# A transformer-like block on 8 cores: where the small tiles lie in SBUF

## The diff under test

Only the order of allocation changes. The tiles whose size in a partition is no multiple of 512 bytes are taken out of their places and allocated last. The other tiles keep their order. All names, shapes, instructions, orders, waits and transfers stay.

Sizes in a partition, by the constants of the kernel: wgate_hi and wgate_lo 64 bytes each, cols 164, rows 6,692, consts 1,128, minus_half 256, the others of the small ones 96 bytes and less, logits, best, place and gate_of 128, spread_raw 256. Ahead of wgate_hi ten tiles stand in both kernels (w0_hi to wt_all), all of them of sizes that are multiples of 512 bytes.

```diff
         out_w = sb("out_w", [P, 3, 4 * P], BF16)
         wt_all = sb("wt_all", [P, 2, P])
-        wgate_hi = sb("wgate_hi", [P, 2, E], F32R)
-        wgate_lo = sb("wgate_lo", [P, 2, E], F32R)
-        cols = sb("cols", [P, NCOLS])
         centre = sb("centre", [P, P])
-        rows = sb("rows", [P, NROWS])
-        consts = sb("consts", [P, NCONST])
...
         ident_own = sb("ident_own", [P, HALVES, P], BF16)
-        bias_sum = sb("bias_sum", [P, 4])
-        var = sb("var", [P, HALVES, 3 * T])
-        half = sb("half", [P, 3 * T])
-        minus_half = sb("minus_half", [P, P], BF16)
-        small = sb("small", [P, 3 * T + 2])
...
         xn = sb("xn", [P, HALVES, T, P])
+        picks = sb("picks", [P, HALVES, 2, T, 2, E])
+        gates = sb("gates", [P, HALVES, T, 2 * LO0])
+        gT = sb("gT", [P, HALVES, W], F32R)
...
         raw1 = sb("raw1", [P, W1_RING, W1_TILES * P])
+        wgate_hi = sb("wgate_hi", [P, 2, E], F32R)
+        wgate_lo = sb("wgate_lo", [P, 2, E], F32R)
+        cols = sb("cols", [P, NCOLS])
+        rows = sb("rows", [P, NROWS])
+        consts = sb("consts", [P, NCONST])
+        bias_sum = sb("bias_sum", [P, 4])
+        var = sb("var", [P, HALVES, 3 * T])
+        half = sb("half", [P, 3 * T])
+        minus_half = sb("minus_half", [P, P], BF16)
+        small = sb("small", [P, 3 * T + 2])
         stats = sb("stats", [P, HALVES, T, 6])
         mom = sb("mom", [P, HALVES, T, 2])
         rstd = sb("rstd", [P, HALVES, T])
         logits = sb("logits", [P, HALVES, T, E])
         best = sb("best", [P, HALVES, T, 8])
         place = sb("place", [P, HALVES, T, 8], mybir.dt.uint32)
-        picks = sb("picks", [P, HALVES, 2, T, 2, E])
         gate_of = sb("gate_of", [P, HALVES, T, E])
         last_gate = sb("last_gate", [P, HALVES, T])
         lean = sb("lean", [P, HALVES, 2, T, 2])
-        gates = sb("gates", [P, HALVES, T, 2 * LO0])
-        gT = sb("gT", [P, HALVES, W], F32R)
...
```

More of the change, by code:

```diff
@@ L274, in macaron @@
         ident_own = sb("ident_own", [P, HALVES, P], BF16)
-        bias_sum = sb("bias_sum", [P, 4])
-        var = sb("var", [P, HALVES, 3 * T])
-        half = sb("half", [P, 3 * T])
-        minus_half = sb("minus_half", [P, P], BF16)
-        small = sb("small", [P, 3 * T + 2])
-        neg_half, warm_in, warm_out = small[:, 0:3 * T], small[:, 3 * T:3 * T + 1], small[:, 3 * T + 1:3 * T + 2]
         x = sb("x", [P, TT, P])
@@ L289, in macaron @@
         xn = sb("xn", [P, HALVES, T, P])
[L290 to L295, removed]
         picks = sb("picks", [P, HALVES, 2, T, 2, E])
-        gate_of = sb("gate_of", [P, HALVES, T, E])
-        last_gate = sb("last_gate", [P, HALVES, T])
-        lean = sb("lean", [P, HALVES, 2, T, 2])
         gates = sb("gates", [P, HALVES, T, 2 * LO0])
@@ L310, in macaron @@
         y_buf = sb("y_buf", [P, 2, W])
-        spread_raw = sb("spread_raw", [LO0 + E, P], BF16)
         gw = sb("gw", [P, HALVES, 11, W])
@@ L316, in macaron @@
         scores_sum = sb("scores_sum", [P, HALVES, W])
-        astats = sb("astats", [P, HALVES, T, 6])
-        amom = sb("amom", [P, HALVES, T, 2])
-        arstd = sb("arstd", [P, HALVES, 3 * T])
         spk = sb("spk", [P, TT, 3 * P], BF16)
@@ L323, in macaron @@
         fired = sb("fired", [P, W], BF16)
-        square_sum = sb("square_sum", [P, HALVES, 3 * T])
         stage = gw[:, :, :, :].rearrange("p c a n -> p (c a n)")
@@ L329, in macaron @@
         raw1 = sb("raw1", [P, W1_RING, W1_TILES * P])
+        wgate_hi = sb("wgate_hi", [P, 2, E], F32R)
[8 more added lines that the diff above has]
+        small = sb("small", [P, 3 * T + 2])
+        stats = sb("stats", [P, HALVES, T, 6])
+        mom = sb("mom", [P, HALVES, T, 2])
+        rstd = sb("rstd", [P, HALVES, T])
+        logits = sb("logits", [P, HALVES, T, E])
+        best = sb("best", [P, HALVES, T, 8])
+        place = sb("place", [P, HALVES, T, 8], mybir.dt.uint32)
+        gate_of = sb("gate_of", [P, HALVES, T, E])
+        last_gate = sb("last_gate", [P, HALVES, T])
+        lean = sb("lean", [P, HALVES, 2, T, 2])
+        spread_raw = sb("spread_raw", [LO0 + E, P], BF16)
+        astats = sb("astats", [P, HALVES, T, 6])
+        amom = sb("amom", [P, HALVES, T, 2])
+        arstd = sb("arstd", [P, HALVES, 3 * T])
+        square_sum = sb("square_sum", [P, HALVES, 3 * T])
+        ident, head2 = consts[:, C_ID:C_ID + P], consts[:, C_HEAD:C_HEAD + P]
+        expert = consts[:, C_RANK:C_RANK + E]
+        own = consts[:, C_OWN:C_OWN + HALVES]
+        wgate = consts[:, C_GATE:C_HEAD].rearrange("p (m e) -> p m e", e=E)
+        neg_half, warm_in, warm_out = small[:, 0:3 * T], small[:, 3 * T:3 * T + 1], small[:, 3 * T + 1:3 * T + 2]
         def scan_rows(c):
```

## The program it belongs to

```python
x = x + 0.5 * L0_ffn(layernorm(x))       # 8 experts, top 2, 128 -> 176 -> 128, silu(gate) * up
x = x + L0_attn(layernorm(x))            # gated linear attention, a scan over 512 tokens
x = x + 0.5 * L0_ffn(layernorm(x))
x = x + 0.5 * L1_ffn(layernorm(x))       # 8 experts, top 2, 128 -> 512 -> 128, silu
x = x + L1_attn(layernorm(x))            # spiking attention, 16 heads
x = x + 0.5 * L1_ffn(layernorm(x))       # x: (4, 512, 128) fp32
```

## Where the time went without the edit

| | before |
|---|---|
| median of 3 runs | 196.03 us |
| profiled execution: time, span of its slowest core | 195.42 us, 193.6 us |
| TensorE matmuls | 188.0 us busy (97%), 1,542 of them |
| TensorE weight loads | 177.2 us (92%) |
| VectorE, ScalarE, GpSimd | 147.3 (76%), 95.2 (49%), 77.8 us (40%) |
| chain that ended last | PE 94%, DVE 2%, issue 1%, POOL 1% |
| ScalarE's wait for the first weights | 2.7 us |
| transfers | 9.20 MB in 5,383 packets |

### Its profile

The page is one execution under the profiler, slowest core; times in us unless marked ns, Lnnn a source line. Parts: engine busy times, 40 slices in busy tenths (PEclk is TensorE's granted clock), DMA queues, the critical chain, the costliest instruction groups (busy, mean ns, idle before and its releaser), DMA issues.

```text
span 193.6 us, 4360 instructions; the slowest of 8 cores (193.1 to 193.6 us)
## 1 busy us (share of the span) xinstructions
PE 188.0 (97%) x1542; PEld 177.2 (92%) x1542; DVE 147.3 (76%) x460; ACT 95.2 (49%) x265; POOL 77.8 (40%) x94
## 2 busy tenths in 40 slices
PE   7999999999999999999999999999999989999993
PEld 5889998999898999999999999999988777999992
DVE  1388777889698768958879867889878966667853
ACT  3265644640640343552467747657475421667550
POOL 5110594001031066947755854146441511254620
PEclk9999999999999999999999999999999999999999
DMA  5999633000000014442000000000000000000000
GB/s 113 191 317 314 237 108 112 2 0 0 3 2 3 0 36 132 107 110 59 0 0 3 0 0 3 2 2 3 0 0 3 0 0 5 0 0 2 3 0 27
DMA packets 5383, 9.20 MB, mean 48 GB/s; under 512 B 754, under 2 KB 2162, under 8 KB 5362
## 3 DMA queue, kind: packets, MB, share of 16 engines
q1 hardware_dynamic: 5074, 8.83, 16.1%
q10 hardware_dynamic: 288, 0.10, 0.2%
HBM read 8.80 MB, written 0.13 MB: 46 GB/s over the span
## 4 chain that ended last, share of the span: by engine, by line
PE 94%; DVE 2%; issue 1%; POOL 1%; ACT 0%; DVEq 0%; POOLq 0%
PE bank L411 89%; PE bank L1333 3%; PE bank L559 1%; PE bank L626 0%; DVE x_own L1366 0%; POOL rstd L460 0%; ACT gw L1077 0%; DVE x_own L1348 0%; PE bank L751 0%; PE bank L554 0%; PE bank L548 0%; DVE fired L1087 0%; DVE stats L501 0%; PE bank L769 0%; DVE x_own L1107 0%
## 5 line engine op out<-in xcount | busy, mean ns | idle before, releaser
L411 PE MATMUL bank<-xT_hi,w_hi 128*128 128x256 f32 x162 | 49.0, 302 | 0.0
L1265 ACT ACTIVATE hid<-bank,cols 128x256 f32<-128x256 f32 x96 | 38.6, 475 | 18.5 <-PE bank L411 18.3
L411 PE MATMUL bank<-xT_lo,w_hi 128*128 128x256 f32 x162 | 45.6, 281 | 0.0
L411 PE MATMUL bank<-xT_hi,w_lo 128*128 128x256 f32 x162 | 45.5, 281 | 0.0
L1284 POOL TENSOR_TENSOR h_lo<-hid,h_hi 128x512 fp32r<-128x512 f32 x21 | 30.8, 1467 | 35.5 <-DVE h_hi L1274 35.5
L411 PEld LDWEIGHTS bank<-xT_hi,w_hi 128*128 128x128 f32 x162 | 30.6, 189 | 0.2 <-issue 0.2
L411 PEld LDWEIGHTS bank<-xT_hi,w_lo 128*128 128x128 f32 x162 | 30.7, 190 | 0.0
L411 PEld LDWEIGHTS bank<-xT_lo,w_hi 128*128 128x128 f32 x162 | 30.5, 188 | 0.0
L411 PE MATMUL bank<-idle_rows 128*128 128x256 bf16 x209 | 28.6, 289 | 1.2 <-POOL idle_rows L1585 1.1
L1159 ACT ACTIVATE s_buf<-bank 128x256 f32<-128x256 f32 x44 | 16.9, 384 | 25.9 <-PE bank L411 25.6
L1274 DVE CAST h_hi<-hid 128x512 fp32r<-128x512 f32 x44 | 22.9, 528 | 7.7 <-PE bank L411 4.3
(11 more groups left out here) (184 smaller groups left out, 331.7 us busy)
## 6 DMA issues: line engine op xcount, KB each, us to landing
raw<-in_w SPq DMA_DIRECT2D x16, 256.0 KB, 3.0
rows<-in_rows SPq DMA_DIRECT2D x1, 836.5 KB, 10.1
gw<-in_w SPq DMA_DIRECT2D x1, 512.0 KB, 8.1
w_down<-in_w SPq DMA_DIRECT2D x1, 448.0 KB, 9.9
gw<-in_w SPq DMA_DIRECT2D x1, 384.0 KB, 7.6
gw<-in_wt SPq DMA_DIRECT2D x1, 320.0 KB, 9.1
x<-in_x SPq DMA_DIRECT2D x2, 128.0 KB, 3.2
gw<-in_w SPq DMA_DIRECT2D x2, 128.0 KB, 4.5
```

The costliest lines, as they stand in the source:

```text
L411: return nc.tensor.matmul(dst, lhsT, rhs, start=start, stop=stop)
L1265: nc.scalar.activation(half_of(hid[:, G % HIDS, :], k), half_of(UP[G % 2], k), ACT.Silu, bias=cols[:, t:t + 1]).then_inc(m_silu, 1)
```

## A guess before measuring

The prediction took TensorE's throughput to bound the kernel. At most 0.1 us from the raw matmuls and 0 to -0.3 us from the first loads summed to 0 to -0.4 us; it forecast 195.9 us, range 195.2 to 196.8.

## Timing with the edit

About level: a run takes 0.35% more time than it did.

The changed kernel takes 196.84 us (median of 12 runs, 196.25 to 197.45) against 196.06 us (12 runs). The ratio is 1.0035, 95% interval 1.002 to 1.005: slower by 0.78 us.

A forecast was written before the change was run, and what follows sets the result against it.

The forecast's parts named there:

- TensorE's throughput bounds the kernel: Whole kernel: TensorE has 94% of the span in the chain of waits; its longest waits for another engine are 1.1 and 0.6 us.
- the 0.4 us that were called noise: Whole kernel: the upper size of the summed gain, 0 to -0.4 us, held to be within the noise of the measurement.
- 2 to 3 ns show, and a longer single latency need not cost throughput: TensorE matmuls: misplaced tiles cost 2 to 3 ns each, but matmuls overlap, 122 ns each, so throughput need not suffer.
- a gain of 0.1 us: TensorE, the 32 matmuls moving raw: 0.1 us saved if all three nanoseconds of each were saved.
- four groups of matmuls: TensorE: moving xT_whole with weights gw 383 ns, wt_in_rows 381; moving raw 278 ns, moving w_down 275.
- "Well placed" and "misplaced": Tiles in SBUF: starting at a multiple of 512 bytes from the first tile, or at another offset; only access price can change.
- The sum, 0 to -0.4 us: Whole kernel: the TensorE and first-load terms together, a gain of 0 to 0.4 us, within the noise.
- The term for the first transfers, 0 to -0.3 us: Loads at the start: first weights land about 5.9 us in, ScalarE waited 2.7 us, TensorE runs fillers; 0 to -0.3 us.
- The way to a slower kernel that was named: All matmuls: equal residues make several engines' accesses coincide, 1 ns on each of 1,542, 1.5 us, 197.5 us; slower given 0.22.

## Review

### Why the prediction was wrong

**What made the kernel slower.** Half of TensorE's matmuls (750 of 1,542) are three-part ones: products of a high and a low part, each with a new load of weights. They follow each other at a rate that depends on how far the large tiles, which TensorE streams, lie from the weights that it loads meanwhile, modulo 512 bytes. The change made this distance 256 bytes for all of them (before: 160 for the activations xT_hi and xT_lo, 416 for the hidden values h_hi and h_lo). Trains of these matmuls now settle at 120 ns from start to start; before most of them wandered between 115 and 122 ns. Over the 559 steps in such trains from 75 us on (323 moving xT, 236 moving h) the mean rose by 1.2 and 1.3 ns, from 118.4 and 118.3 to 119.5 and 119.6, together 0.67 us. The cores take 0.71 us more from there to the last matmul, of the 0.78 us measured. Three runs show the cause. The kernel before with nothing but 96 and 256 unused bytes, which give it the distances of the change, took 196.76 us. The changed kernel with every tile moved by 32 bytes, which keeps the distances, took 196.82 us. The changed kernel with 32 bytes put between the weights and the large tiles, and all else in the changed order, took 195.39 us.

**"TensorE's throughput bounds the kernel" was right.** Its share of the chain stayed at 94%, its longest waits at 1.1 and 0.6 us, and all the lost time lies in it. This should have warned: where one engine is busy for 97%, one nanosecond in each of its 1,542 matmuls is 0.8%, four times the 0.4 us that were called noise.

**"2 to 3 ns show, and a longer single latency need not cost throughput" is the step that failed.** The forecast put the cost of the new places on TensorE at nothing, or at a gain of 0.1 us; it was a loss of 0.7 us. The forecast compared the mean lengths of four groups of matmuls. None of them was of the kind that fills the kernel, the three-part one with split weights, and those groups measured the same after the change (275, 383, 278 and 382 ns against 275, 383, 278 and 381). A mean length of overlapping matmuls hides the distance of their starts: the three-part groups went from 281 to 282 or 283 ns. The starts in the timeline would have shown distances that wander between 115 and 122 ns already before the change, in a train without any wait. That spread was the room which a layout could win or lose, some 600 times over, and one train of the kernel before ran at 120 ns from end to end on four of its cores.

**"Well placed" and "misplaced" was the wrong measure.** The forecast sorted tiles by whether they start at a multiple of 512 bytes from the first one. A tile's own place did not count: with everything 32 bytes later nothing changed (196.82 against 196.84 us). Two places taken together do: with the old layout 32 bytes later from x on, which moves the large tiles against the weights, the kernel took 194.71 us. The forecast also misread where the change puts them. It said that all large tiles move to multiples of 512 bytes from the first one. But mask, 1,280 bytes in a partition, stays ahead of them, so that they lie 256 bytes past such a multiple. That is the distance of 256 bytes, the worst of those tried; 288 bytes for all pairs, as equal among themselves, gave 195.10 and 195.39 us. A distance of 0, which the forecast had in mind, was not run.

**The sum, 0 to -0.4 us, had the wrong sign** for that reason; the measured change is +0.78 us, to just above the upper end of the range (196.84 against 196.8 us). The term for the first transfers, 0 to -0.3 us, did not show: from the 33rd to the 558th matmul the cores take 65.6 to 65.7 us in both kernels, but for one with a clock drop. The spread of the cores before that comes from when the starts of each core's filler matmuls go from 213 to 109 ns apart, and is there in the kernel before as well.

**The way to a slower kernel that was named came nearest.** It said that accesses at one common remainder fall together, 1 ns on each of 1,542 matmuls, 1.5 us, 197.5 us. The size for one matmul was near (1.2 to 1.3 ns), but it is paid by some 600 and not by all. The cause that it named, accesses of several engines that meet, is not what the traces point to. The accesses are probably TensorE's own two, since settled trains stay at 120 ns while the work of VectorE, ScalarE and GpSimd beside them varies. That is an inference and was not isolated: the run that put pads around the four moving tiles took 195.85 us, but it also shifted hid, s_buf and gw by 64 bytes or more. In that run, the only one with two different distances modulo 256, a train that goes from h back to xT takes 127 or 128 ns for that step in 63 of 88 cases, so the moving tile has a part in it.

### What to carry to other kernels

Where TensorE is busy nearly all the time, look at the distances between the starts of its matmuls, not at their mean lengths. If they wander or settle above the shortest that occur, try pads in steps of 32 bytes between the weights and the tiles that stream against them: here that moved the whole kernel between 194.71 and 196.84 us without one instruction changed. Equal remainders are no aim in themselves; measure several, and fix the layout when comparing other changes, since a small tile between the weights and the large ones can move the time: 32 bytes made 0.7% here, in both layouts.

### What the runs showed of the hardware

- A train of fp32r matmuls of 256 columns, each with a new 128x128 weight load, mostly finds a steady repeating pattern after two to eight matmuls. Patterns seen: 120 ns throughout at a distance of 256 bytes; 120, 116, 117, 119, 122 ns, and in one train of four cores 120 ns throughout, with xT at 160 and h at 416; 113, 113, 114 ns and a slower one of 117 to 119 with xT at 192 and h at 448; 116, 117, 117 or 116, 118, 119 ns at 288. Why these, and what repeats in hardware, stays open.
- The distance modulo 512 bytes does not tell everything: at 288 bytes the two layouts tried differ by 0.2 us in growth (-0.58 and -0.78 us), and within one kernel trains of the same tiles settle into different patterns, by how they begin. Only eight layouts were timed. In seven of them the two distances are equal modulo 256, so that 256 would serve as well as 512; a larger number (1,024, 2,048) was not tried apart.
- The Trainium skill, SBUF — State Buffer, section "Who interferes with whom", gives TensorE two independent read ports, one for the moving operand and one for the weight load, and has it wait for nobody. The traces agree in so far as the order of the tiles did not change a settled train (120.0 ns in the old order and in the new) and none is seen to change with the other engines' work. They speak against the two reads being independent in time: 32 more bytes between the weights and the large tiles move the same train from 120.0 to 117.8 ns. Here the measurement decides; that the two reads are what meets was not isolated.
- In some executions one core drops to the lower clock level in the scan stage and is later from there on: granted clock 0.67 from 47.5 to 51 us and 1.6 us lost on core 4 of the changed kernel. A core with such a mean clock (0.991) stands in executions of the old and of the new layout.
